# Edge stage of a graph network: one-hot products with stationary operands of 128 columns instead of 125

### Which function is being tuned?

```python
def _L0_gnn_ref(X, W, edge_src, edge_dst, edge_vals):
    Z = jnp.matmul(X, W)
    msg = Z[edge_src] * edge_vals[:, None]
    agg = jax.ops.segment_sum(msg, edge_dst, num_segments=X.shape[0])
    return jax.nn.relu(agg)
...
x = _layernorm(x + _L0_gnn_ref(x, L0_gnn_W, src, dst, edge_weight), axis=-1)
x = _layernorm(x + _L1_gnn_ref(x, edge_index, node_vec1, ...), axis=-1)
x = _layernorm(x + _L2_gnn_ref(x, edge_index, ...), axis=-1)
x = _layernorm(x + _L3_gnn_ref(x, edge_index, ...), axis=-1)
```

### Which lines change?

The source one-hots get 1,256 columns instead of 1,250, as a buffer and as the width of the comparison. A stationary operand still begins at a multiple of 125, and now has 128 columns, so it reaches three columns into the next tile (or, for the last tile, into columns that no source id meets). The product therefore writes 128 partitions of PSUM, of which the last three are not read; the region and the product that clears it are widened to 128 partitions, and both readers take the first 125 alone.

```diff
+REACH = -(-(NODES - TILE + 128) // 8) * 8
...
-        onehot = place("onehot_source", [128, SETS, NODES], BF16)
+        onehot = place("onehot_source", [128, SETS, REACH], BF16)
...
         def region(b):
-            return psum[0:TILE, (b % 2) * 3 * BANK:(b % 2) * 3 * BANK + TILES * SPAN * BAND]
+            return psum[:, (b % 2) * 3 * BANK:(b % 2) * 3 * BANK + TILES * SPAN * BAND]
...
-                view = region(b).rearrange("p (j k d) -> p j k d", k=SPAN, d=BAND)[:, :, 1:SPAN, :]
+                view = region(b)[0:TILE].rearrange("p (j k d) -> p j k d", k=SPAN, d=BAND)[:, :, 1:SPAN, :]
...
-                        v.tensor_scalar(onehot[0:TILE, k, :], ids[0:TILE, 0:NODES], cols[0:TILE, 0, bass.ds(t + k, 1)], None,
+                        v.tensor_scalar(onehot[0:TILE, k, :], ids[0:TILE, 0:REACH], cols[0:TILE, 0, bass.ds(t + k, 1)], None,
                                         ALU.is_equal).then_inc(oh_ready, 1)
...
-                    pe.matmul(psum[0:TILE, at:at + 2], zero[:, 0:TILE], zero[:, 0:2], start=True, stop=True, skip_group_check=True)
+                    pe.matmul(psum[:, at:at + 2], zero[:, :], zero[:, 0:2], start=True, stop=True, skip_group_check=True)
...
-                        mm = pe.matmul(region(b)[:, k * 128:(k + 1) * 128], onehot[0:TILE, q, k * TILE:(k + 1) * TILE],
+                        mm = pe.matmul(region(b)[:, k * 128:(k + 1) * 128], onehot[0:TILE, q, k * TILE:k * TILE + 128],
...
-                view = region(b).rearrange("p (j k d) -> p j k d", k=SPAN, d=BAND)
+                view = region(b)[0:TILE].rearrange("p (j k d) -> p j k d", k=SPAN, d=BAND)
```

### Where does the old version spend its time?

How to read it: one execution, slowest core, us unless ns; L and a number is a source line. 1 busy time by engine, 2 the same in 40 slices (tenths; PEclk the granted TensorE clock), 3 DMA queues, 4 the chain that set the end, 5 groups by cost and what they waited for, 6 DMA issues and landing times. The chain is left out here.

```text
span 2371.8 us, 39811 instructions
## 1 busy us (share of the span) xinstructions
PE 2105.3 (89%) x15006; PEld 1637.7 (69%) x15006; DVE 1588.6 (67%) x3087; ACT 955.6 (40%) x1442; POOL 655.5 (28%) x488
## 2 busy tenths in 40 slices
PE   5999979998999998999998999998988987878883
PEld 5999937887877887877887877887774543333331
DVE  6779654778654877664877664777664045899964
ACT  0222214666333666333666333666220131244442
POOL 0000025101554101553101554101520000477763
PEclk8999979999999999999999999999999997999887
DMA  2000141889520889421979421888826000000001
GB/s 72 23 34 24 42 136 48 145 145 164 108 68 26 148 144 168 102 68 37 151 134 161 105 68 32 143 149 162 196 65 151 11 21 0 0 1 1 0 0 44
DMA packets 488367, 195.82 MB, mean 83 GB/s; under 512 B 441289, under 2 KB 457673, under 8 KB 488181
## 3 DMA queue, kind: packets, MB, share of 16 engines
q1 hardware_dynamic: 488181, 193.31, 40.0%
HBM read 62.94 MB, written 25.45 MB: 37 GB/s over the span
## 5 line engine op out<-in xcount | busy, mean ns | idle before, releaser
L718 PE MATMUL psum<-turned_probability_parts,values_high 125*128 125x125 bf16 x1600 | 282.2, 222 | 51.8 <-DMA turned_probability_parts<-probability_parts 28.3
L918 DVE CUSTOM_DVE_ANT_0 probabilities<-psum,counts 125x1250 f32<-125x1250 f32 x160 | 233.5, 1459 | 133.5 <-PE psum L720 133.5
L1460 ACT ACTIVATE probabilities<-probabilities,row_peaks 125x1250 f32<-125x1250 f32 x160 | 214.5, 1340 | 179.0 <-DVE row_peaks L922 179.0
L720 PE MATMUL psum<-turned_probability_parts,values_low 125*128 125x125 bf16 x1600 | 281.4, 222 | 0.0
L719 PE MATMUL psum<-turned_probability_parts,values_high 125*128 125x125 bf16 x1600 | 281.2, 222 | 0.0
L1658 DVE SCALAR_TENSOR_TENSOR probability_parts<-probabilities,row_masses,probability_parts 125x1250 bf16<-125x1250 f32 x160 | 247.8, 1549 | 15.1 <-ACT probability_parts L1470 15.0
L1988 POOL TENSOR_TENSOR logs_and_shifts<-logs_by_source,target_shifts_spread 125x1250 f32<-125x1250 f32 x80 | 208.0, 2616 | 128.8 <-ACT target_shifts_spread L2121 69.4
L1470 ACT ACTIVATE probability_parts<-probabilities,row_masses 125x1250 bf16<-125x1250 f32 x160 | 214.0, 1337 | 47.6 <-DVE row_masses L930 33.3
L2227 PE MATMUL psum<-probabilities_turned,values_and_ones 125*65 125x512 f32 (+1 forms) x480 | 199.1, 561 | 21.8 <-ACT probabilities_turned L2138 11.4
L718 PEld LDWEIGHTS psum<-turned_probability_parts,values_high 125*128 125x128 bf16 x1600 | 159.2, 100 | 75.0 <-issue 65.1
L2227 PEld LDWEIGHTS psum<-probabilities_turned,values_and_ones 125*65 125x65 f32 x480 | 66.4, 148 | 140.1 <-issue 119.6
(11 more groups left out here) (325 smaller groups left out, 5101.0 us busy)
## 6 DMA issues: line engine op xcount, KB each, us to landing
weight_stage<-in_L_gnn_m_w SPq DMA_DIRECT2D x32, 256.0 KB, 2.9
block_inputs_kept<-nodes SPq DMA_DIRECT2D x8, 896.0 KB
counts_kept<-counts_by_target_rows SPq DMA_DIRECT2D x10, 625.0 KB, 3.1
logs_kept<-counts SPq DMA_DIRECT2D x1, 5468.8 KB
nodes<-block_inputs_kept SPq DMA_DIRECT2D x12, 448.0 KB
turned_probability_parts<-probability_parts SPq DMA_TRANSPOSE x320, 3.6
counts_by_target<-counts_kept SPq DMA_DIRECT2D x2, 2187.5 KB
logs_by_source<-logs_kept SPq DMA_DIRECT2D x1, 4375.0 KB
```

Source lines behind the costliest of these rows:

```text
L718: pe.matmul(out, lh, rh, start=first, stop=False, skip_group_check=True)
L720: return pe.matmul(out, ll, rh, start=False, stop=last, skip_group_check=True)
L918: dve.tensor_tensor_reduce(prob[0:TILE, T % 2, :], scores, fx.count_src[0:TILE, i, 0:NODES], scale, MASKED, ALU.add, ALU.max, p[:, 0:1]).t ...
L1460: nc.scalar.activation(prob[0:TILE, T % 2, :], prob[0:TILE, T % 2, :], ACT.Exp, bias=fx.peak[0:TILE, T % 2, 1:2], accum_out=fx.mass[0:TILE ...
```

### How fast was the old version?

| what | before |
|---|---|
| median time | 2372.89 us |
| the profiled execution, its span | 2371.8 us |
| TensorE busy, whole span | 2105.3 us (89%) |
| VectorE busy, whole span | 1588.6 us (67%) |
| ScalarE busy, whole span | 955.6 us (40%) |
| one-hot products (line 456) | 2,200, from 22.6 to 278.6 us |
| source one-hots (line 384) | 220, median 542 ns |

### Faster or slower?

New time over old: 0.9967, so close to no change.

The changed kernel takes 2367.89 us (median of 13 runs, 2360.23 to 2372.73); the kernel before, on the same chip, 2373.35 us (13 runs). The ratio is 0.9967 with a 95% interval of 0.9958 to 0.9976: 0.33% faster, some 8 us. The two medians by themselves lie 5.5 us apart (a ratio of 0.9977) and the two means 7.1 us (0.9970), so the whole time alone says no more than that the gain is between 5 and 8 us. A second measurement beside other experiments gave 0.9958 (0.9942 to 0.9973).

The account below looks back on a forecast made before the run. The prediction took TensorE's pace to bound the edge stage from 80 us on. Savings of 2.6 us from the products and at most 1.4 us from first loads, about 4 us, gave 2369.0 us, between 2364.5 and 2373.5 us.

Parts of the forecast that it names:

- TensorE sets the end of the stage from 80 us on: Edge stage, first 280 us: TensorE never pauses from 80 us, so only a shorter one-hot product ends the stage earlier.
- 1.5 ns less for each product, 2.6 us in all: Edge-stage one-hot products: 57.8 ns falls to 56.3 ns, for some 1,750 of the 2,200 products behind 80 us.
- 1.4 us at most from the first load of each run: Edge stage: the shorter first load of each run of 50 saves some 40 ns, for 35 bands.
- the sum: Edge stage: 2.6 us from the product pace plus at most 1.4 us from first loads, about 4 us; later stages follow unchanged.
- VectorE's longer one-hots could become the last wait: Late edge-stage bands, VectorE at 19.13 of 20 us: TensorE idles, its clock drops, about 2378 us; slower by over 0.2%: 0.06.
- Before 80 us nothing, since TensorE waits for VectorE: Edge stage before 80 us: TensorE waits for VectorE's one-hots, so no gain was counted there.
- The likeliest case: Whole kernel: 2369.0 us, a time within 0.2% of the kernel before, chance 0.56.

### Why was the prediction right in direction and range, and too small in its sum?

The main cause: at 128 columns TensorE loads a bf16 stationary operand faster, 98 instead of 138 ns for the one-hot products and 91 instead of 132 ns for the clears (three small products ahead of each band that set its part of PSUM to zero), and behind 80 us TensorE sets the pace of the edge stage. The marker below is the start of the first product of the first layer, which comes when the edge stage is over. It stands 8.12 us earlier (275.53 instead of 283.65 us), and the kernel takes 2367.89 us instead of 2373.35 us (ratio 0.9967). With 127 columns instead of 128 everywhere the load took 139 ns and the kernel 2376.17 us beside 2374.69 us for the kernel before: the cause is the load's step at 128, not wider operands. The new row length of the one-hots alone gave a ratio of 0.9991 with an interval that holds 1.

Point by point:

- "TensorE sets the end of the stage from 80 us on." Right. It is busy 20.00 of 20 us before and after, and nearly all of the 8.1 us arise there: the ninth group of fifty products starts at 77.75 us before and 77.52 us after, only 0.23 us apart.
- "1.5 ns less for each product, 2.6 us in all." Right in kind, a little low: 57.8 ns fell to 55.8 ns, 2.0 ns, where 56.3 ns had been taken from another stage with 128 columns. Over the 1,800 products from the ninth group on that is 3.6 us.
- "1.4 us at most from the first load of each run." A run of fifty shrank by 0.14 us, of which the pace gives 0.10 us, so some 0.04 us are left at its edge: 1.3 us over 32 bands. Both terms together were forecast at 4.0 us; with the products alone widened the marker moved by 4.62 us, and by 4.87 us if it is counted from the start of the ninth group.
- The step that failed is the sum: it named only the one-hot products. The diff also gives the three clearing products of each band 128 columns, and they stand in TensorE's queue between two bands, where the gap from the first of them to the next product fell from 0.26 to 0.16 us. That term was missing. With the clears alone widened the marker moved by 3.54 us and the ratio was 0.9985 (0.9973 to 0.9996); 3.5 + 4.6 = 8.1 us; counted from the ninth group on, the clears bring 3.25 us. A product that does almost no work, one partition by two columns, still pays for its whole load.
- "VectorE's longer one-hots could become the last wait." They did not: the one-hot took 542 ns before and after, and VectorE was busy 18.77 us of the 20 us from 180 us on.
- "Before 80 us nothing, since TensorE waits for VectorE." Right for the change. What VectorE did there was not all work, though: putting off the wait for its own last instruction at the end of six steps, with nothing else changed in the kernel before, brought the marker forward by 10.6 us, more than the change.

The likeliest case was put at 2369.0 us and within 0.2%, with 0.56; what came, faster by more than 0.2%, was given 0.38. With the measured 3.5 us of the clears the same sum gives some 2365.5 us. That the measured median, 2367.89 us, lies nearer to the forecast than to this is luck: the stage that the change touches ended 8.12 us earlier and not 4, but the two medians are only 5.5 us apart, and the stage from about 415 to 1675 us alone varies by up to 11 us from trace to trace.

Why a faster load shows so little in the pace is settled too. With 96 instead of 128 moving columns the kernel with 125-column loads kept its 57.8 ns, while the kernel with 128-column loads fell by 13.0 ns, to some 43 ns. So at 125 columns the load was the limit of each product, 2 ns above the moving columns, and at 128 the moving columns are. The change had room for 2 ns here only since 128 columns move for each load.

The Trainium skill (TensorE: Matmul & The Clock Gate, section Weight-path perf modes) ties the fast weight load to 128 weights and a type other than FP32. The runs agree: 139 ns at 127 columns and 98 ns at 128 in bf16, while in the trace before the change f32 loads of 128x128 and of 128x125 take about the same (189 and 187 ns on average in the first 420 us).

### What carries over to other kernels?

Give a bf16 stationary operand exactly 128 columns, even if the last few are thrown away, wherever its load is not hidden; it pays little when each load is followed by 128 moving columns (2 ns) and much when by fewer (15 ns at 96). When a change alters a shape, list every instruction whose shape it alters, also those that do no work: the clears were 5% as many as the products and brought some 40% of the gain (3.54 of 8.12 us at the marker). And where an engine pauses after a wait for itself in a loop, try that wait elsewhere before believing the name that the profile gives.

### What did the runs show of the hardware that was not expected?

- The load's cost does not grow evenly: 104 ns with 64 columns, 132 with 125, 133 with 127 and 91 with 128, for a stationary operand of one partition. For 125 partitions it was 138, 139 and 98 ns at 125, 127 and 128 columns: the partitions hardly count.
- A wait of VectorE for its own last instruction, ahead of a new loop with bounds from registers, left it idle for 1.84 to 2.42 us in each of six bands. Which part of the loop's entry takes that time was not tried.
- In the kernel with 125 stationary and 96 moving columns (the third part of the edge weights left out) each group of fifty products took about 5.57 us from 22.8 us until about 60 us, and 3.09 us from 64.06 us on, although the granted clock of the windows from 20 to 80 us was 1.00 throughout. Its rows at either end:

```profile
54.37 5.57 PE L456 MATMUL psum<-onehot_band,onehot_source 125*125 x50 [0.49 <-DVE onehot_band L389]
64.06 3.09 PE L456 MATMUL psum<-onehot_band,onehot_source 125*125 x50
```

  The loads tell more than the clock column here. In these slow groups a load took 230 ns at the median, and 138 ns in the group from 64.06 us on. In the kernel before, loads of 229 ns stand in three groups from 33.7 to 52.2 us for which the column does show a lower clock, 0.64, and loads of 230 ns in its first group, from 22.6 to 27.5 us, where it again shows 1.00. So the slow groups look like TensorE at its lower clock level, with a column that does not show it; why it stayed so until about 60 us, with TensorE busy for at least 9.4 us in each 10 from 30 us on, is not explained by these runs. A granted clock of 1.00 is no proof of full pace.
